# Latent attention: GpSimd's subtraction ordered behind VectorE's widened inverses, norms moved between steps, routing moved at the experts' entry

## The diff under test

GpSimd's low part of unit m now waits until VectorE has widened the inverses of unit m - 2. GpSimd's first work for the latents waits until VectorE has scaled the first half of the norm ahead of them. In the first half of the units the pieces of the side work move by a step. In unit 10 the norm, which was gathered in the unit's second step and finished in its third, is spread over the first step (statistics), the second (inverse root), the third (two scalings) and the first of unit 11 (two scalings). At the experts' entry the second half's routing ends before VectorE's second low part, and TensorE turns the routing rows before its second down product.

```diff
         if m:
             self.high(pool, nc.gpsimd.tensor_copy, m)
+            if m >= self.AHEAD:
+
+                pool.wait_ge(self.inverted, m - self.AHEAD + 1)
             self.low(pool, nc.gpsimd.tensor_tensor, m)
...
         moe.down(pe, first, 0, first=True)
+        moe.turn_rows(pe, r, 1, 7)
         moe.down(pe, first, 1)
-        moe.turn_rows(pe, r, 1, 7)
...
         moe.multiply(dve, first, 1)
+        moe.route_end(dve, r, 1)
         moe.low_inner(dve, first, 1)
-        moe.route_end(dve, r, 1)
...
-    TO_LATENTS = {"spread": (0, 2), "invert": (0, 3), "scale0": (1, 0), "scale1": (1, 1), "turn": (1, 3), "store": (1, 3),
-                  "project": (2, 1), "copy": (2, 1), "square": (2, 2), "means": (2, 3), "root": (3, 0), "weigh0": (3, 1),
+    TO_LATENTS = {"spread": (0, 1), "invert": (0, 2), "scale0": (1, 1), "scale1": (1, 2), "turn": (1, 3), "store": (1, 3),
+                  "project": (2, 0), "copy": (2, 0), "square": (2, 1), "means": (2, 2), "root": (3, 1), "weigh0": (3, 2),
                   "weigh1": (3, 2), "turn2": (4, 1), "high2": (4, 1), "low2": (4, 2), "last": (5, 1)}
...
         pool.wait_ge(attend.probs_used, len(attend.step_of))
+        pool.wait_ge(self.norm.normed_v, 4 * self.norm.place(1, 0) + 4)
         folded.rope_parts(pool, 0, 2)
...
-            if (m, t) == (to_end["norm"], 5):
+            if (m, t) == (to_end["norm"], 4):
                 for n in range(2):
                     dve.wait_ge(latent_out.added[0], n + 1)
                     norm.gather(dve, 2, 2 * n)
                     norm.gather(dve, 2, 2 * n + 1)
+            if (m, t) == (to_end["norm"], 5):
+                norm.spread(dve, 2, 0)
+                norm.invert_by_newton(dve, 2, 0)
             if (m, t) == (to_end["norm"], 6):
-                normalize(2, 0)
+                norm.scale(dve, 2, 0)
+                norm.scale(dve, 2, 1)
+            if (m, t) == (to_end["norm"] + 1, 4):
+                norm.scale(dve, 2, 2)
+                norm.scale(dve, 2, 3)
```

## The program it belongs to

```python
x = x + _L0_ffn_ref(_layernorm(x, axis=-1), ...)      # experts, also after L0_attn_b
x = x + _L1_attn_b_ref(_layernorm(x, axis=-1), ...)   # latent attention
x = x + _L1_ffn_ref(_layernorm(x, axis=-1), ...)

def _L0_ffn_ref(...):
    probs = jax.nn.softmax(router_logits.astype(jnp.float32), axis=-1)
    top_vals, top_idx = jax.lax.top_k(probs, TOP_K)            # 8 of 64
    ...
    h = jax.nn.silu(g) * u
    h = h * rw[:, :, None]
    out = jnp.einsum('tei,eih->th', h, w_down)

def _L1_attn_b_ref(...):
    q = jnp.concatenate([q_nope, q_pe], axis=-1)
    k = jnp.concatenate([k_nope, k_rope], axis=-1)
    scores = jnp.einsum('bqhd,bkhd->bhqk', q, k) * scale
    probs = jax.nn.softmax(scores.astype(jnp.float32) + mask, axis=-1)
    out = jnp.einsum('bhqk,bkhd->bqhd', probs, v).reshape(bs, seq_len, H * DV)
    return out @ wo
```

## Baseline

| | before |
|---|---|
| median of 3 runs | 1968.16 us (1965.09 to 1969.01) |
| profiled execution, its own time | 1965.67 us |
| its span | 1963.9 us |
| TensorE busy | 1825.7 us, 93% |
| VectorE busy | 1091.3 us, 56% |
| ScalarE busy | 912.7 us, 46% |
| GpSimd busy | 696.7 us, 35% |
| mean granted TensorE clock | 0.973 |

### One profiled run, no edit

How to read it: one execution, slowest core, us unless ns; L and a number is a source line. 1 busy time by engine, 2 the same in 40 slices (tenths; PEclk the granted TensorE clock), 3 DMA queues, 4 the chain that set the end, 5 groups by cost and what they waited for, 6 DMA issues and landing times. The chain is left out here.

```text
span 1963.9 us, 30277 instructions
## 1 busy us (share of the span) xinstructions
PE 1825.7 (93%) x10557; PEld 1253.3 (64%) x10557; DVE 1091.3 (56%) x1854; ACT 912.7 (46%) x1934; POOL 696.7 (35%) x627
## 2 busy tenths in 40 slices
PE   6999899999999998899999997799998888989997
PEld 3333688888887565788888884333335666777775
DVE  6775444444445564444444446788846666565543
ACT  3687333333333565433333334378764444434431
POOL 5100466666664110566666654300003333221200
PEclk9899999999999999999999999899999999999998
DMA  4300444444430500544444421660000000000000
GB/s 128 89 1 1 110 113 112 112 112 112 112 96 2 137 2 25 139 112 112 112 110 110 112 67 35 114 133 1 1 1 22 1 1 2 1 1 2 1 12 11
DMA packets 136967, 121.70 MB, mean 62 GB/s; under 512 B 84353, under 2 KB 122713, under 8 KB 136633
## 3 DMA queue, kind: packets, MB, share of 16 engines
q1 hardware_dynamic: 136857, 120.24, 24.9%
HBM read 111.41 MB, written 8.65 MB: 61 GB/s over the span
## 5 line engine op out<-in xcount | busy, mean ns | idle before, releaser
L1385 DVE TENSOR_TENSOR e_inner_lo<-e_inner,e_inner_hi 128x512 fp32r<-128x512 f32 x192 | 246.9, 1286 | 392.8 <-ACT e_inner_hi L1354 392.6
L1373 POOL TENSOR_TENSOR e_wsilu<-e_silu,e_rw 128x512 f32<-128x512 f32 x192 | 261.7, 1363 | 226.4 <-ACT e_silu L1348 178.8
L1324 PE MATMUL psum<-e_x_hi,e_w_hi 128*128 128x512 f32 x768 | 304.4, 396 | 8.1 <-DVE e_inner L1393 7.8
L1324 PE MATMUL psum<-e_x_lo,e_w_hi 128*128 128x512 f32 x768 | 300.2, 391 | 0.0
L1324 PE MATMUL psum<-e_x_hi,e_w_lo 128*128 128x512 f32 x768 | 299.6, 390 | 0.0
L1348 ACT ACTIVATE e_silu<-psum 128x512 f32<-128x512 f32 x192 | 114.8, 598 | 347.5 <-PE psum L1324 347.4
L1380 POOL TENSOR_TENSOR e_w_lo<-e_raw,e_w_hi 128x384 fp32r<-128x384 f32 x180 | 221.3, 1229 | 129.3 <-ACT e_w_hi L1361 116.1
L1324 PEld LDWEIGHTS psum<-e_x_hi,e_w_hi 128*128 128x128 f32 x768 | 144.6, 188 | 50.1 <-DVE e_inner L1393 16.9
L1080 DVE TENSOR_REDUCE c_mx<-psum 128x1 f32<-128x1024 f32 x128 | 150.5, 1219 | 27.9 <-PE psum L949 27.4
L1324 PEld LDWEIGHTS psum<-e_x_hi,e_w_lo 128*128 128x128 f32 x768 | 144.6, 188 | 30.9
L1324 PEld LDWEIGHTS psum<-e_x_lo,e_w_hi 128*128 128x128 f32 x768 | 144.8, 189 | 29.0
(11 more groups left out here) (355 smaller groups left out, 3269.4 us busy)
## 6 DMA issues: line engine op xcount, KB each, us to landing
e_rw<-e_rw_dram SPq DMA_DIRECT2D x60, 384.0 KB, 5.2
e_rw<-e_rw_dram SPq DMA_DIRECT2D x60, 256.0 KB, 5.4
e_raw<-in_L_ffn_w_gate SPq DMA_DIRECT2D x64, 192.0 KB, 2.6
e_raw<-in_L_ffn_w_up SPq DMA_DIRECT2D x64, 192.0 KB, 2.6
e_raw<-in_L_ffn_w_down SPq DMA_DIRECT2D x32, 384.0 KB, 3.6
e_rw<-e_rw_dram SPq DMA_DIRECT2D x68, 128.0 KB, 4.9
c_parts_dram<-c_part SPq DMA_DIRECT2D x8, 384.0 KB, 2.5
a_qs<-a_parts_dram SPq DMA_DIRECT2D x42, 64.0 KB, 2.3
```

Source lines behind the costliest of these rows:

```text
L1324: last = nc.tensor.matmul(bank[u % 2][:], self.w[a][s][:, KC * which + k, j * P:(j + 1) * P], self.x[b][:, k, h * HALF:(h + 1) * HALF], st ...
L1373: self.core.nc.gpsimd.tensor_tensor(self.wsilu[:, u % 2, :], self.silu[:, u % 2, :], self.rw[s][:, j, h * HALF:(h + 1) * HALF], ALU.mult). ...
L1385: self.core.nc.vector.tensor_tensor(self.inner_parts[1][:, u % 3, :], self.inner[:, u % 2, :], self.inner_parts[0][:, u % 3, :], ALU.subtr ...
```

## On the chip

The kernel now needs 1.3% less time.

| | before | after |
|---|---|---|
| median | 1966.62 us (4 runs, 1962.22 to 1969.01) | 1940.73 us (4 runs, 1939.64 to 1940.93) |
| profiled span | 1963.9 us | 1937.9 us |
| TensorE busy | 1825.7 us | 1817.9 us |
| mean granted clock | 0.973 | 0.977 |

The ratio is 0.9874, with a 95% interval of 0.9859 to 0.9889: the kernel is 25.9 us faster.

What follows compares the result with a forecast made beforehand. In the latent attention's short units the path was taken to run from VectorE's widened inverses to TensorE's transposes. Terms 11 + 2 + 5 + 1 - 2 + 2 + 2 = 21 us gave about 1947 us, range 1936 to 1959.

Steps and rivals of the forecast that it cites:

- The copy stands behind a whole GpSimd instruction: Latent attention's short units: a VectorE SBUF-only instruction waits out GpSimd's running one; copy 2.28 us against 0.43 us.
- 11 us from eight idle times of TensorE, and 2 us of clock: Latent attention: about 1.4 us off each of TensorE's eight 2.3 us waits, some 11 us; perhaps 2 us from granted clock.
- The norm of unit 10: 4 us net: Unit 10: inverse root before GpSimd starts gains 5 us, clock 1 us; longer early step and two scalings cost 2 us.
- The side work moved in units 0 to 3: 2 us gained: Latent attention, units 0 to 3: the moved pieces of side work should give some 2 us.
- Routing at the experts' entries: 1 us at each: Experts' entries: routing ends earlier, second low part and its down product later; 1 us each, 2 us for both.
- The strongest counter-case: Latent attention: ScalarE's next copy held 1.5 us in 14 units, 21 us back, time stays 1968 us; same-time chance 0.06.

## Looking back

### Why the prediction came out right, and where its terms were off

The prediction was 1947 us within 1936 to 1959, 21 us less than before; measured were 1940.7 us, 25.9 us under the 1966.6 us of the kernel before. The main cause is the wait on GpSimd: VectorE's widening copy of the inverses no longer stands behind GpSimd's subtraction, the low part. With that wait alone the kernel was 17.7 us faster; with all of the change except the wait, 13.8 of the 25.9 us came back. The two differ in part because the wait alone also took 2.3 us off units 9 and 10, which inside the change the spread norm takes. That the sum came out as near as it did is in part luck: one term had the wrong sign, the norm of unit 10 was counted too low, and a gain of 2.8 us was not counted at all.

*The copy stands behind a whole GpSimd instruction.* Right. It took 1.2 to 2.4 us in seven units and ended 0.28 us behind GpSimd's subtraction each time; after the change it takes 0.43 us in all sixteen. Reading its source from PSUM, in two units of the kernel before and with the order unchanged, brought it to 0.69 us in the middle of a subtraction. So the order matters to this copy because its source lies in SBUF. The prediction took any VectorE instruction on SBUF alone to wait, and that is too wide: a reciprocal in SBUF took its usual 0.19 us beside the same subtraction.

*11 us from eight idle times of TensorE, and 2 us of clock.* The sum of 13 us is close to the 13.8 us that the wait is worth inside the change, but the split was off. Only seven of the eight idle times stood behind a long copy; at the eighth, the longest, the copy took 0.43 us, and what the low part had held up was the norm's inverse root in unit 0. The share of the clock was set too low. In the two units with the PSUM source the copies became 3.4 us shorter and the units 6.5 us: behind idle times of 2.35 and 2.30 us the granted clock of the two units was 0.90 and 0.91, so a part of the matmuls ran at the lower level, 1.2 GHz; with the idle times at 0.61 and 0.63 us it was 1.00, and all ran at 2.4 GHz.

*The norm of unit 10: 4 us net.* The mechanism was right, the size was off: the norm's move alone gave 7.6 us. The prediction subtracted 2 us for a longer early step and for two scalings beside GpSimd. The two scalings do meet a sum (1.69 us, where two took 0.72 in unit 1 of the kernel before), but TensorE does not wait for them: VectorE still idles 0.78 us behind them until the next scores are there. The clock was counted at 1 us; the same 227 matmuls were busy 2.6 us less at a granted clock of 1.00 than at 0.90.

*The side work moved in units 0 to 3: 2 us gained.* This step failed, in its sign. With the table of these units put back, the changed kernel took 1933.0 us, 7.7 us less than with the moves, 5.9 of them in units 0 to 8. The moves put the norm's inverse root of unit 0, one scaling of unit 1 (1.37 us instead of 0.41) and all four weighing instructions of unit 3 into the steps in which GpSimd adds (three of the four were held up there, where one had been): the same collision that the rest of the change removes. The prediction had the rule in hand and did not ask, for each moved piece, in which step GpSimd works.

*Routing at the experts' entries: 1 us at each.* The sum is near, the place is not. TensorE's idle 2.31 us stood at the first entry; at the second it was 0.78 us in the profiled execution of the kernel before. The first pass over the experts, by the starts of its products, took 411.0 to 411.4 us in the three profiled executions with the moved routing and 413.6 to 414.9 in the five without it. The second pass took 413.0, 413.4 and 419.0 us with it and 413.0 to 413.8 without: there TensorE now idles 2.58 us ahead of turning the routing rows, where it idled 0.71, and no gain shows. So the routing gave some 3 us at the first entry. It was not run by itself.

*Not counted: GpSimd's first work for the latents waits for a norm.* From the first to the second half of the up products of the feed-forward layer before the latent attention, all five traces without this wait show 56.0 to 56.1 us and all three with it 53.2 to 53.4. In the kernel before, two operations of that norm's inverse root took 1.05 and 1.11 us beside GpSimd's first work; in the kernel after, 0.17 and 0.16. So the wait is worth 2.8 us; it too was not run by itself.

*The strongest counter-case,* that ScalarE's next latent copy would wait for the later low part, 1.5 us in each of 14 units, did not come: in the kernel after, ScalarE waits for it 0.9 us in five places, 0.2 us at the most.

```profile
ACT l_q_whole L2024 <- POOL l_q_lo L2103: 0.9, 5, 0.2
```

### What to carry to other kernels

Where two engines share a way into memory, ask of every short instruction on the critical engine what long instruction of the other one may run beside it; a wait that holds the long one back costs little as long as its result is needed late (here 0.9 us of ScalarE's time in all). Moving work between steps is then judged by the step it goes to, not by the step it leaves. An idle time of TensorE can cost more than its length (here a copy 1.7 us shorter made its unit 3.2 to 3.3 us shorter): look at the granted clock in the stretch behind it before the gain is summed.

### What the runs showed of the hardware

In and around the latent attention of the kernel before, VectorE's copies, products and scalings from SBUF to SBUF waited until GpSimd's running instruction had ended, however small they were: 2.20 us for a product of 128x4 elements that takes 0.16 us alone. VectorE's operations that read PSUM were not held up there (a maximum over 512 columns took 0.68 us beside a sum). Nor were some that read SBUF alone: the statistics of a norm (0.43 us for 256 columns beside a subtraction), and the reciprocal of 128x8, which ran in 0.19 us, 0.56 us into a subtraction that then held the copy.

```profile
1608.41 2.37 POOL L2100 TENSOR_TENSOR l_q_lo<-l_q_whole,l_q_hi 128x1024 fp32r<-128x1024 f32 x1
...
1608.97 0.19 DVE L2122 RECIPROCAL l_inv_one<-l_sums 128x8 f32<-128x8 f32 x1
1609.19 1.87 DVE L2124 COPY l_inv_wide<-l_inv_one 128x512 f32<-128x512 f32 x1
```

The Trainium skill, page "SBUF — State Buffer", section "SBUF: two separate sides", says that the port pair shared by VectorE and GpSimd is an exclusive lock, held for a whole instruction, and that on VectorE's side only operations in a two-port mode, or with two SBUF inputs against a GpSimd instruction that reads SBUF, ask for it. By that rule the traces agree: the small products with two inputs in SBUF waited, and the reads of PSUM did not; the copy and the scalings, with one input, waited as operations in a two-port mode would. The reciprocal and the statistics, with one input too, did not wait, as operations in no two-port mode would; which mode an operation ran in, no run here shows.

The copy from PSUM took 0.69 us and the undisturbed one from SBUF 0.43 us for the same 512 columns, so reading from PSUM has a price of its own here, 0.26 us.
